# Attention's loop over head pairs, written out on every engine

## What was changed

The helper that ran the pairs on three engines writes all eight out, with the number of the pair as a constant, so every semaphore count is a constant too. GpSimd's loop becomes one of the program that writes the kernel. The loops of the expert stage stay.

```diff
-            with pool.Fori(1, PAIRS) as i:
+            for i in range(1, PAIRS):
                 for c in range(CH):
                     for u in range(T):
                         sum_probs(i, c, u)
...
-        def pairs(engine, body):
-
-            body(0, 0, True, False)
-            with engine.Fori(0, (PAIRS - 2) // 2) as j:
-                for par in (1, 0):
-                    body(2 * j + (1 if par else 2), par, False, False)
-            body(PAIRS - 1, 1, False, True)
+        def pairs(body):
+
+            for i in range(PAIRS):
+                body(i, i % 2, i == 0, i == PAIRS - 1)
...
-            pairs(pe, pair)
+            pairs(pair)
...
-            pairs(act, pair)
+            pairs(pair)
...
-            pairs(dve, pair)
+            pairs(pair)
```

## The program it belongs to

```python
xn = _layernorm(x, axis=-1)                      # (1, 2048, 128)
q, k, v = heads(xn @ Wq), heads(xn @ Wk), heads(xn @ Wv)
scores = jnp.einsum('bhqd,bhkd->bhqk', q, k) + bias
attn = jax.nn.softmax(scores, axis=-1)
out = jnp.einsum('bhqk,bhkd->bhqd', attn, v)
...
logits = xn @ router_w
assignments = jnp.argmax(logits, axis=-1)
hid = gelu(jnp.einsum('nd,edf->nef', xn, w1) + b1)
all_out = jnp.einsum('nef,efd->ned', hid, w2) + b2
...
return x + out.reshape(B, S, H * Dh) @ Wo + moe_out
```

## The kernel as it stood

| | before |
|---|---|
| time, median of 3 runs | 1502.81 us (1500.64 to 2316.0) |
| profiled execution: its time, its span | 1506.71 us, 1504.9 us |
| granted TensorE clock, mean | 0.955 |
| TensorE (PE) busy | 1428.9 us, 95% |
| GpSimd (POOL) busy | 1180.4 us, 78% |
| VectorE (DVE) busy | 929.3 us, 62% |
| ScalarE (ACT) busy | 681.0 us, 45% |
| instructions in the profile | 29029 |
| chain that ended last | PE 86%, DVE 6%, issue 5% |

### Profiler output for the unedited kernel

One profiled execution on the slowest core, in us unless ns is written; L12 is line 12 of the kernel. 1 busy time (PEld: TensorE's weight loads), 2 busy tenths in 40 slices (PEclk: granted clock), 3 DMA queues, 4 the chain that ended last, 5 costly groups with the idle time before them and its releaser, 6 DMA issues.

```text
span 1504.9 us, 29029 instructions
## 1 busy us (share of the span) xinstructions
PE 1428.9 (95%) x10501; PEld 815.9 (54%) x10502; DVE 929.3 (62%) x1952; ACT 681.0 (45%) x1007; POOL 1180.4 (78%) x542
## 2 busy tenths in 40 slices
PE   6889999999999999999999999999999999998992
PEld 3445555555555555555555555555555555554781
DVE  8676666766676656766677656766676666750111
ACT  2444444544554444444544435444555454443330
POOL 0589999988888878888888878888888888888004
PEclk9999999999999999999999999999999999999555
DMA  5000100001000100001000100000000200010242
GB/s 162 1 10 10 40 31 3 6 1 54 1 8 1 54 3 3 6 2 53 1 8 1 54 3 3 6 28 27 1 3 2 101 4 1 1 30 1 88 122 71
DMA packets 42234, 37.82 MB, mean 25 GB/s; under 512 B 7313, under 2 KB 38417, under 8 KB 42098
## 3 DMA queue, kind: packets, MB, share of 16 engines
q1 hardware_dynamic: 41074, 33.89, 7.3%
q0 software_dynamic: 1024, 2.10, 0.4%
HBM read 29.93 MB, written 6.05 MB: 24 GB/s over the span
## 4 chain that ended last, share of the span: by engine, by line
PE 86%; DVE 6%; issue 5%; POOL 2%; DMA 0%; ACT 0%; SPq 0%; POOLq 0%; DVEq 0%; ACTq 0%
PE sc L654 29%; PE ob L660 27%; PE mb L637 11%; PE pb L621 4%; DVE mx L1129 3%; PE pb L669 2%; PE pb L677 2%; PE pb L630 2%; PE sc L869 2%; PE pb L645 1%; PE pb L686 1%; PE ob L881 1%; PE pb L881 1%; POOL xs L589 1%; DVE mx_all L1142 1%
## 5 line engine op out<-in xcount | busy, mean ns | idle before, releaser
L567 POOL TENSOR_TENSOR p_sum<-p_sum,probs 128x1024 f32<-128x1024 f32 x448 | 1066.2, 2380 | 118.9 <-ACT probs L961 60.1
L1129 DVE TENSOR_REDUCE mx<-mb 128x2 f32<-128x1024 f32 x331 | 404.6, 1222 | 206.1 <-PE mb L637 205.9
L660 PE MATMUL ob<-probs,v_sb 128*64 128x512 f32 x2048 | 488.3, 598 | 0.0
L963 ACT ACTIVATE probs<-sc 128x1024 f32<-128x1024 f32 x256 | 248.8, 1023 | 357.1 <-PE sc L654 203.8
L1134 DVE CUSTOM_DVE_ANT_0 mb<-mb,max_tables_sb 128x512 f32<-128x512 f32 x346 | 232.7, 710 | 157.2 <-issue 157.2
L960 ACT ACTIVATE probs<-sc,e_near 128x512 f32<-128x512 f32 x256 | 176.3, 689 | 309.3 <-PE sc L654 196.2
L637 PE MATMUL mb<-k_hi,q_hi 64*128 64x512 f32 x1008 | 230.9, 453 | 26.7 <-DVE mx L1129 16.6
L660 PEld LDWEIGHTS ob<-probs,v_sb 128*64 128x64 f32 x2048 | 134.8, 137 | 199.8 <-issue 188.1
L637 PEld LDWEIGHTS mb<-k_hi,q_hi 64*128 64x128 f32 x1008 | 95.0, 184 | 255.6 <-issue 155.3
L654 PE MATMUL sc<-q_hi,k_hi 64*128 64x512 f32 x1024 | 205.3, 396 | 0.1
L654 PE MATMUL sc<-q_lo,k_hi 64*128 64x512 f32 x1024 | 203.7, 393 | 0.0
(11 more groups left out here) (124 smaller groups left out, 930.1 us busy)
## 6 DMA issues: line engine op xcount, KB each, us to landing
max_tables_sb<-bias_by_distance SPq DMA_DIRECT2D x16, 576.0 KB, 4.3
w_sb<-in_L_ffn_w SPq DMA_DIRECT2D x58, 128.0 KB, 2.1
e_near<-bias_by_distance SPq DMA_DIRECT2D x16, 384.0 KB, 4.2
sorted_tokens<-zeros SPq DMA_DIRECT2D x1, 1856.0 KB, 12.4
sorted_outputs<-xs SPq DMA_DIRECT2D x7, 256.0 KB, 2.3
y<-in_L_attn_hidden_states SPq DMA_DIRECT2D x4, 256.0 KB, 3.3
out<-y SPq DMA_DIRECT2D x1, 1024.0 KB, 4.5
wqkv<-in_L_attn_Wk SPq DMA_DIRECT2D x8, 64.0 KB, 2.1
```

What stands on the lines that cost most here:

```text
L567: pool.tensor_tensor(s[:, :, :], s[:, :, :], ring(r)[:, :, :], ALU.add).then_inc(p_summed, 1)
L660: mm = pe.matmul(ob[rows(h), :], v_sb[vpar][:, u, rows(h)], ring(T * c + u)[:, h, :], start=(u == 0), stop=(u == T - 1), tile_position=(0, ...
L963: act.activation(p[:, :, :], s[:, :, :], ACT.Exp).then_inc(exp_done, 1)
L1129: dve.tensor_reduce(mx[c % 2][:, :, at, b], bank[:, :, :], AX.X, ALU.max).then_inc(mb_done, 1)
```

## Measured

New time over old: 0.9967, so close to no change.

The kernel with all pairs written out takes 1495.38 us (median of 8 runs, 1494.32 to 1497.84) against 1501.43 us before (8 runs). One of the eight before took 2316.0 us; it counts in that median, while the ratio leaves it out and compares the other seven, whose median is 1500.64 us. The ratio is 0.9967, 95% interval 0.9954 to 0.9979: a gain of 5.0 us (0.0033 × 1501.43), between 3.2 and 6.9. That is clear of noise, and about half of the 9.7 us that the prediction added up.

What follows compares the result with a forecast made beforehand. The prediction took TensorE to bound attention, so only its stops count: 1502.8 us less 9.7 us for two jumps back (5.61 and 4.07), all else unchanged, gives 1493 us, range 1486 to 1500 us.

Steps and rivals of the forecast that it cites:

- the two jumps back: End of TensorE's loop body over two head pairs, about 337 us apart: removing both saves 9.7 us.
- constant waits: Weight loads of the value products: constant counts bring little, 0.28 us per wait both written out and in the loop.
- new stops at the seams: Seven places where one head pair ends and the next begins: forecast to run without a stop when written out.
- the price of a jump: TensorE's stall and slow restart together at each jump back: 5.61 and 4.07 us, sum 9.7 us.
- marks in neighbouring pairs: A 1.93 us issue piece in each pair's chain of waits: 165.91 us apart inside the body, 171.52 and 169.98 across jumps.
- slow restart: After TensorE's stalls of 2.74 and 2.49 us, sixteen score matmuls take 3.41 us; counted in each jump's cost.
- The rival: Late instructions at seven seams between pairs, 4.8 us each: 34 us added, about 1527 us; no separate chance given.

## Afterwards

### Why the prediction was half right

**What was forecast.** A gain of 9.7 us, to 1493 us, all of it from the two jumps back of the loop over head pairs on TensorE's path; nothing from constant waits; no new stops at the seams of the longer program. Measured were 1495.38 us against 1501.43 us before, ratio 0.9967, so about 5.0 us.

**The main cause was named rightly.** The gain is TensorE's two jumps back, and nothing else that the times can tell apart. With TensorE's program alone written out the kernel had the whole gain (ratio 0.9967); with everything but TensorE's program written out it had none (1.0006, of which the interval leaves at most 1.1 us of gain). With one jump in place of two the ratio was 0.9986, and the trace had one stop of 2.34 us at the jump that was left and none where the other had been. At each jump TensorE, which bounds attention, stood for 1.1 to 2.7 us and waited for nothing that the profile shows. The Trainium skill, Runtime: NRT & Kernel Launch, section Instruction fetch mechanics, says that a taken branch to a place outside the instruction pages at hand makes the engine fetch that page before it goes on. The traces agree in the count: the transfers of the instruction queue that shrinks with TensorE's program are 81 with no jump on TensorE, 85 with one and 87 or 88 with two. But the loops also execute more instructions (575 and 862 more), so not all of these transfers are the jumps'. Nor do they all fall into the stops: with TensorE alone looping the first stop lasts from 549.81 to 552.32 us, and the transfers nearest to it are at 548.3 and 552.8 us. That the stop is this fetch is inferred, not shown; what holds TensorE within it stays open.

**The step that failed is the price of a jump.** The prediction took 5.61 and 4.07 us from one trace, by the distance between marks in neighbouring pairs. That execution did pay them, but it was a dear one: it took 1506.71 us, 3.9 more than the median of 1502.81 us, yet its price was subtracted from that median. A second execution of the same kernel paid 4.22 and 1.03 us, and the kernel in which only TensorE loops 2.60 and 1.17 us: 9.6, 5.3 and 3.8 us for the two, 6.2 on average, beside the 5.0 us by the times. The kernel in which only TensorE loops and the one in which only TensorE does not lie 5.9 us apart (1.0006 less 0.9967, of 1503.5; some 2.7 us either way by the two intervals). Two things vary. The stop itself was 2.3 to 2.7 us at the first jump, and 2.5 or 1.1 at the second. And behind three of the seven stops, of 2.74, 2.49 and 2.62 us, TensorE restarted slowly, with pairs of score matmuls at 0.63 or 0.64 us in place of 0.40; behind the other four it did not, not even after stops of 2.51 and 2.34 us. The prediction counted the slow restart as a part of every jump. All three slow restarts came in the kernel before, where the other engines loop as well, so whether they are chance or partly those loops' doing stays open; the times show no gain from writing those loops out alone (1.0006). That its time of 1493 us came within 2.4 us of the measured one is in part luck: it started from 1502.8 us, 2.2 above the 1500.64 us that is the median of the seven runs before which the ratio compares, and that made up for nearly half of the 4.7 us by which the gain was too large.

**Constant waits bring nothing by themselves: borne out for three engines.** With ScalarE's, VectorE's and GpSimd's counts and jumps taken out together the ratio was 1.0006 (0.9993 to 1.0019). With their loops left in, VectorE's sequencer took 2.87 us for a jump back, but VectorE waits for TensorE there in any case, was set back by 0.34 us, and TensorE stayed busy for 9.87 of 10 us. TensorE's own counts were not separated from its jump by a run; but the 291 us from the 12th finished chunk to the 19th, between the two jumps, were at most 0.4 us shorter in the kernel after.

**The rival did not come.** The longer program might have stopped at each seam and taken 1527 us. Its trace has no stop between pairs: every wait of TensorE's matmuls in attention has a releaser in the profile, and the pairs are 165.70 us apart also where TensorE used to jump.

### What to carry to other kernels

A loop on the engine costs at its jump back on the bounding engine, here some 2.5 us each time by the times (5.0 us for two); on an engine that waits at that place anyway a jump of 2.87 us set the work back by 0.34. So count jumps on the path: with only two of them in 1500 us there was a third of a per cent to win. A stop read from one trace is a sample of one: look for it in several executions before it is multiplied, and price the stop and what follows it apart.

### What the runs showed of the hardware

The slow restart does not follow from the length of a stop alone. After 2.49 us (the second jump of the first trace of the kernel before) TensorE restarted with pairs of score matmuls at 0.64 us and a mean granted clock of 0.72 from 888 to 894 us; after 2.51 us, with TensorE alone looping, the pairs took 0.40 us and the clock was 1.00. The slow case after 2.62 us looks like this, in busy times and clock from 552 us on in the second trace of the kernel before:

```profile
552.00:562.00 10.00, 7.38 (x38) 4.00 (x34) 2.80 (x12) 2.97 (x5) 4.21 (x3) 0.83 0.01 4
```

The mean of 0.83 is a mixture of the two levels, 2.4 and 1.2 GHz; with TensorE alone looping the same seam had 1.00 throughout.

The opening differs between executions too, and moves all that follows. Busy times from 41 to 52 us, where attention begins, in the second trace of the kernel before and then in the first:

```profile
41.00:52.00 11.00, 7.65 (x38) 5.44 (x39) 5.78 (x16) 4.69 (x7) 0.00 (x0) 0.61 0.01 1
```

```profile
41.00:52.00 11.00, 7.64 (x49) 5.41 (x50) 6.50 (x18) 5.72 (x9) 0.36 (x1) 0.84 0.01 1
```

With 0.61 in place of 0.84, 38 matmuls were done in place of 49, and the third finished chunk was copied at 183.63 in place of 181.01 us: 2.6 us, as much as a jump, from the same program. Both means are mixtures of the two levels; in the 21 us ahead TensorE was busy for 18.07 us at 1.00 in both traces. The clock need not be all of it: with TensorE alone written out it was 0.84 in this stretch as well, and that copy came at 182.24 us.

Two small operations of VectorE (128 × 16 elements each) took 0.38 us together in two traces near 211 us, and 2.5 to 2.6 us in the other four, where they ended with an operation of GpSimd. The Trainium skill, SBUF — State Buffer, section SBUF: two separate sides, says that VectorE with two inputs in SBUF and GpSimd take a pair of ports by an exclusive lock, and that the loser waits for the whole instruction. This case's traces agree where time was lost: 213.30 + 2.56 against 208.38 + 7.44, both 215.8 us. Where none was lost they do not show such a lock, as the pair ran from 213.27 to 213.65 us while GpSimd's row, a rough one, has it busy from 208.54 to 216.00. By an estimate from thirds of GpSimd's rows the difference is one of phase: its third operation began 0.04 us after VectorE's pair where 2.2 us were lost (213.34) and 0.24 us after it where nothing was (213.51).
